# Macaron block with causal attention: narrow score tiles in plain fp32, TensorE's waits moved into its streams, value copies moved to ScalarE

### What does this kernel compute?

```python
x = x + 0.5 * ffn(layernorm(x), w_gate, w_up, w_down)
x = x + attention(layernorm(x), ln_gamma, ln_beta, w_qkv, w_out, b_out)   # 16 heads of 64, causal
x = x + 0.5 * ffn(layernorm(x), w_gate, w_up, w_down)
# attention, one batch item: x is 512 x 128
q, k, v = split(einsum('nd,ed->ne', xn, w_qkv))       # 512 x 1024 each, q * 64 ** -0.5
sim = einsum('hid,hjd->hij', q, k); sim = where(causal, -max, sim)
out = softmax(sim) @ v
y = einsum('ne,de->nd', out, w_out) + b_out
```

### What was edited?

The first query tile of every pair (`q == 0`, 128 x 128) is scored from plain fp32 copies; the other tiles keep their three products. For this VectorE writes the first 128 columns of the keys once more as fp32 (`keys_first`), and ScalarE writes the first 128 columns of the queries as fp32 in place of their split part (`queries_first`). The copy of the projected values moves from VectorE to ScalarE, the high part of the query and key weights for turns 0 and 2 moves from ScalarE to GpSimd, and `add_outputs` moves later on VectorE. On TensorE the semaphore waits that stood together at the head of a stage are placed between the products and transposes of the stage ahead, and some that another wait already covers are dropped. The two new semaphores `queries_first_ready` and `keys_first_ready` are declared beside the others (not shown).

```diff
--- before.py
+++ after.py
...
@@ -258,6 +259,11 @@
                 pool.wait_ge(wqk_hi_ready, i)
                 weights_rest(group_cols(i))
 
+            def qk_weights(i):
+                pool.wait_ge(qk_loaded[i], 16)
+                pool.tensor_copy(wqk_hi[:, group_cols(i)], wqk[:, group_cols(i)]).then_inc(wqk_hi_ready, 1)
+                qk_weights_lo(i)
+
             pool.wait_ge(constants_ready, 1)
             factors(0)
             factors(1)
@@ -299,7 +305,7 @@
                 for s in range(3 * n + 3, 3 * n + 6):
                     normalise(s)
                 if n in (0, 2):
-                    qk_weights_lo({0: 2, 2: 3}[n])
+                    qk_weights({0: 2, 2: 3}[n])
             for c in range(CHUNKS):
                 factors(2 * CHUNKS + c)
 
@@ -367,9 +373,17 @@
                 act.activation(pt[:, s % SLOTS, 0:blocks, 0:DH],
                                b_s[s % SLOTS][0][:, 0:blocks * DH].rearrange("p (b q) -> p b q", q=DH), ACT.Copy).then_inc(pt_ready[0], 1)
 
+            def queries_first(n):
+                act.wait_ge(queries_done, n - 1)
+                act.activation(q_sb[n % 2][:, 0:P], b_o[:, 0:P], ACT.Copy, scale=SM_SCALE).then_inc(queries_first_ready, 1)
+
+            def copy_values(kt):
+                act.wait_ge(values_done, kt + 1)
+                act.activation(v_sb[:, 1, kt, :], b_v[:, :], ACT.Copy).then_inc(values_copied, 1)
+
             def queries_hi(n):
                 act.wait_ge(queries_done, n - 1)
-                act.activation(q_hi[n % 2][:, :], b_o[:, :], ACT.Copy, scale=SM_SCALE).then_inc(queries_hi_ready, 1)
+                act.activation(q_hi[n % 2][:, P:], b_o[:, P:], ACT.Copy, scale=SM_SCALE).then_inc(queries_hi_ready, 1)
 
             def copy_output(n):
                 act.wait_ge(pv_done, n + 1)
@@ -409,8 +423,9 @@
                     break
                 exponentials(3 * n + 5, 0)
                 exponentials(3 * n + 5, 1)
-                if n in (0, 2):
-                    qk_weights_hi({0: 2, 2: 3}[n])
+                if n < VROUNDS:
+                    copy_values(n)
+                queries_first(n + 2)
                 queries_hi(n + 2)
             copy_probs(3 * LAST)
             exponentials(3 * LAST + 2, 0)
@@ -553,18 +568,18 @@
                 dve.wait_ge(keys_done, n - 1)
                 dve.tensor_copy(k_hi[n % 2][:, :], b_k[:, :]).then_inc(keys_hi_ready, 1)
 
+            def keys_first(n):
+                dve.wait_ge(keys_done, n - 1)
+                dve.tensor_copy(k_sb[n % 2][:, 0:P], b_k[:, 0:P]).then_inc(keys_first_ready, 1)
+
             def keys_lo(n):
                 dve.wait_ge(keys_hi_ready, n - 1)
                 dve.tensor_tensor(k_lo[n % 2][:, :], b_k[:, :], k_hi[n % 2][:, :].bitcast(FP32), ALU.subtract).then_inc(keys_lo_ready, 1)
 
             def queries_lo(n):
                 dve.wait_ge(queries_hi_ready, n - 1)
-                dve.scalar_tensor_tensor(q_lo[n % 2][:, :], b_o[:, :], SM_SCALE, q_hi[n % 2][:, :].bitcast(FP32),
+                dve.scalar_tensor_tensor(q_lo[n % 2][:, P:], b_o[:, P:], SM_SCALE, q_hi[n % 2][:, P:].bitcast(FP32),
                                          ALU.mult, ALU.subtract).then_inc(queries_lo_ready, 1)
-
-            def copy_values(kt):
-                dve.wait_ge(values_done, kt + 1)
-                dve.tensor_copy(v_sb[:, 1, kt, :], b_v[:, :]).then_inc(values_copied, 1)
 
             def add_outputs():
 
@@ -600,27 +615,25 @@
                 maxima(3 * n + 4, 0)
                 if n == LAST - 1:
                     break
+                recips(3 * n + 3, 0)
                 maxima(3 * n + 4, 1)
-                recips(3 * n + 3, 0)
+                recips(3 * n + 3, 1)
                 maxima(3 * n + 5, 0)
-                recips(3 * n + 3, 1)
                 maxima(3 * n + 5, 1)
                 recips(3 * n + 4, 0)
                 recips(3 * n + 4, 1)
                 keys_hi(n + 2)
                 recips(3 * n + 5, 0)
                 keys_lo(n + 2)
-                if n < VROUNDS:
-                    copy_values(n)
+                keys_first(n + 2)
                 recips(3 * n + 5, 1)
                 queries_lo(n + 2)
-                if n == LAST - 2:
-                    add_outputs()
             recips(3 * LAST, 0)
             maxima(3 * LAST + 1, 1)
             recips(3 * LAST, 1)
             recips(3 * LAST + 1, 0)
             recips(3 * LAST + 1, 1)
+            add_outputs()
             maxima(3 * LAST + 2, 0)
             maxima(3 * LAST + 2, 1)
             copy_probs(3 * LAST)
@@ -761,39 +774,39 @@
                 elif s == 3:
                     pe.wait_ge(early_q_ready, 3)
                     pe.wait_ge(early_k_ready, 3)
-                elif s % 3 == 0:
-                    pe.wait_ge(queries_lo_ready, n - 1)
-                    pe.wait_ge(keys_lo_ready, n - 1)
-                if s >= SLOTS:
-
-                    for ready in pt_ready:
-                        pe.wait_ge(ready, s - SLOTS + 1)
-                if n < 2:
-                    products = ((q_sb, k_sb),)
-                else:
-                    products = ((q_lo, k_hi), (q_hi, k_lo), (q_hi, k_hi))
                 for i, q in enumerate(tiles_of(s)):
+                    if n < 2 or q == 0:
+                        products = ((q_sb, k_sb),)
+                    else:
+                        products = ((q_lo, k_hi), (q_hi, k_lo), (q_hi, k_hi))
                     for j, (q_part, k_part) in enumerate(products):
                         for h in range(2):
+                            if s >= SLOTS and i == 0 and j == 0:
+
+                                pe.wait_ge(pt_ready[h], s - SLOTS + 1)
                             last = pe.matmul(b_s[s % SLOTS][h][:, block_cols(s, i)], q_part[n % 2][half(h), q * P:(q + 1) * P],
                                              k_part[n % 2][half(h), 0:(q + 1) * P], start=j == 0, stop=j == len(products) - 1)
                 last.then_inc(scores_done, 1)
 
             def transpose_probs(s):
-                blocks = cols_of(s) // P
-
-                pe.wait_ge(exps_ready, 2 * s + 2)
-                if s % 3 == 0 and 0 < s < 3 * LAST:
-
-                    pe.wait_ge(keys_lo_ready, s // 3)
-                    if s <= 3 * VROUNDS:
-                        pe.wait_ge(values_copied, s // 3)
+                n, blocks = s // 3, cols_of(s) // P
+                if s == 0 or s >= 3 * LAST:
+                    pe.wait_ge(exps_ready, 2 * s + 2)
                 for h in range(2):
                     if s == 2:
                         pe.wait_ge(first_probs_ready, h + 1)
                     else:
                         pe.wait_ge(probs_ready, 2 * (s if s < 2 else s - 1) + h + 1)
                     for b in range(blocks):
+                        if s < 3 * LAST and (h, b) == (1, 1) and s % 3 < 2:
+
+                            pe.wait_ge(exps_ready, 2 * (s + 1) + 2)
+                        if s < 3 * LAST and (h, b) == (1, 2) and s % 3 == 2 and n > 0:
+
+                            pe.wait_ge(queries_lo_ready, n)
+                        if s < 3 * LAST and (h, b) == (0, 2) and s % 3 == 2 and n > 0:
+
+                            pe.wait_ge(queries_first_ready, n)
                         for part in range(2):
                             rows, at = half(part), (h * blocks + b) * DH
                             last = pe.transpose(b_s[s % SLOTS][part][:, at:at + DH], prob[h][rows, s % SLOTS, b * P:(b + 1) * P],
@@ -826,8 +839,9 @@
 
                 n, tiles, blocks = s // 3, tiles_of(s), cols_of(s) // P
                 g = n * 2 // VGROUP
-                for ready in pt_ready:
-                    pe.wait_ge(ready, s + 1)
+                if s >= 3 * LAST - 1:
+                    for ready in pt_ready:
+                        pe.wait_ge(ready, s + 1)
                 for kt in range(tiles[-1] + 1):
                     if tiles == (0, 1):
                         src, dst = ((0, 2), (2, 3))[kt], slice(kt * P, 2 * P)
@@ -843,8 +857,6 @@
             def pair_values(n):
                 if n == 0:
                     pe.wait_ge(early_v_ready, QT)
-                else:
-                    pe.wait_ge(queries_lo_ready, n)
                 for i in range(3):
                     tiles = tiles_of(3 * n + i)
                     last = step_values(3 * n + i, b_o[:, tiles[0] * P:(tiles[-1] + 1) * P], i == 0, i == 2)
@@ -861,8 +873,19 @@
                 if n == 0:
                     pe.wait_ge(o_loaded, 16)
                 pe.wait_ge(o_ready, n + 1)
-                outputs(n, 0, chunk(b_acc, 0), start=n == 0)
-                last = outputs(n, 1, chunk(b_acc, 1), stop=n == LAST - 2)
+                for q in range(QT):
+                    if q == 1:
+
+                        pe.wait_ge(exps_ready, 2 * (3 * n + 3) + 2)
+                    if q == 2:
+
+                        pe.wait_ge(keys_lo_ready, n + 1)
+                        pe.wait_ge(keys_first_ready, n + 1)
```

(6 more changed lines are left out.)

### What did one profiled run look like?

How to read it: one execution, slowest core, us unless ns; L and a number is a source line. 1 busy time by engine, 2 the same in 40 slices (tenths; PEclk the granted TensorE clock), 3 DMA queues, 4 the chain that set the end, 5 groups by cost and what they waited for, 6 DMA issues and landing times.

```text
span 105.2 us, 2840 instructions; the slowest of 8 cores (104.5 to 105.2 us)
## 1 busy us (share of the span) xinstructions
PE 98.9 (94%) x1046; PEld 77.2 (73%) x1046; DVE 80.6 (77%) x293; ACT 69.8 (66%) x205; POOL 47.4 (45%) x89
## 2 busy tenths in 40 slices
PE   4999988999999999999999999999999899999990
PEld 1358846552758897898888889879879697876880
DVE  0566574597996999899899989989989979268561
ACT  5116904769959659866966985696696498573620
POOL 6324124669708742930883392096068053622000
PEclk9999999999999999999999999999999999999999
DMA  2898950000000000000000000000000000000002
GB/s 57 191 260 125 327 212 0 0 3 0 9 0 0 3 6 0 6 0 0 0 0 6 3 0 6 0 0 6 0 0 9 0 0 0 6 0 0 0 3 97
DMA packets 2317, 3.52 MB, mean 33 GB/s; under 512 B 384, under 2 KB 1408, under 8 KB 2304
## 3 DMA queue, kind: packets, MB, share of 16 engines
q1 hardware_dynamic: 2304, 3.34, 12.1%
HBM read 3.08 MB, written 0.26 MB: 32 GB/s over the span
## 4 chain that ended last, share of the span: by engine, by line
PE 78%; DVE 10%; ACT 6%; POOL 2%; issue 2%; DVEq 0%; ACTq 0%; POOLq 0%
PE bank L839 15%; PE bank L778 14%; PE bank L799 10%; PE bank L663 6%; PE bank L856 5%; PE bank L676 5%; PE bank L652 4%; PE bank L716 4%; ACT prob L360 4%; PE bank L751 4%; PE bank L654 3%; PE bank L653 3%; DVE bank L532 3%; PE bank L658 2%; PE bank L748 2%
## 5 line engine op out<-in xcount | busy, mean ns | idle before, releaser
L290 POOL TENSOR_SCALAR prob<-prob,rrec 128x128 f32<-128x128 f32 (+3 forms) x62 | 31.9, 535 | 32.9 <-DVE rrec L538 32.9
L360 ACT ACTIVATE prob<-bank,negm 128x128 f32<-128x128 f32 (+2 forms) x64 | 33.2, 539 | 9.0 <-DVE negm L532 9.0
L532 DVE CUSTOM_DVE_ANT_0 bank<-bank,mask 128x128 f32<-128x128 f32 (+2 forms) x64 | 29.6, 514 | 1.4 <-PE bank L778 0.9
L839 PE MATMUL bank<-pt,v 128*64 128x128 f32 (+1 forms) x288 | 19.4, 287 | 0.1
L839 PEld LDWEIGHTS bank<-pt,v 128*64 128x64 f32 x288 | 16.2, 137 | 3.5 <-issue 2.0
L367 ACT ACTIVATE pt<-bank 128x384 f32<-128x384 f32 (+1 forms) x24 | 11.9, 536 | 6.0 <-PE bank L799 6.0
L543 DVE COPY pt<-bank 128x384 f32<-128x384 f32 (+1 forms) x24 | 13.2, 596 | 2.2 <-PE bank L799 2.2
L360 ACT ACTIVATION_READ_ACCUMULATOR prob<-bank,negm 128x1 f32 x64 | 13.9, 217 | 0.0
L799 PEld LDWEIGHTS bank<-ident,prob 64*128 64x128 f32 x320 | 11.0, 139 | 2.4 <-issue 1.3
L799 PE MATMUL bank<-ident,prob 64*128 64x64 f32 x320 | 12.3, 225 | 0.2
L538 DVE RECIPROCAL rrec<-rsum 128x1 f32<-128x1 f32 (+1 forms) x48 | 7.6, 158 | 2.6 <-ACT prob L360 2.0
(11 more groups left out here) (81 smaller groups left out, 161.9 us busy)
## 6 DMA issues: line engine op xcount, KB each, us to landing
wqk<-w_qk SPq DMA_DIRECT2D x4, 256.0 KB, 7.9
wffn_i<-w_ffn SPq DMA_DIRECT2D x3, 192.0 KB, 4.8
wv<-w_v SPq DMA_DIRECT2D x2, 256.0 KB, 7.1
wo<-w_o SPq DMA_DIRECT2D x1, 512.0 KB, 7.9
xres<-x SPq DMA_DIRECT2D x2, 128.0 KB, 2.6
out<-xres SPq DMA_DIRECT2D x2, 128.0 KB, 2.0
bout<-b_out SPq DMA_DIRECT2D x1, 128.0 KB, 7.8
vec<-vectors SPq DMA_DIRECT2D x1, 1.0 KB, 6.2
```

The costliest lines, as they stand in the source:

```text
L290: last = pool.tensor_scalar(cols, cols, stat(rrec, s, i, h), 1.0, ALU.mult, ALU.mult)
L360: last = act.activation(prob[h][:, s % SLOTS, cols], b_s[s % SLOTS][h][:, cols], ACT.Exp, bias=stat(negm, s, i, h), scale=-1.0, accum_out= ...
L532: last = dve.tensor_tensor_reduce(tile, tile, mask[:, SEQ - P * (q + 1):], scale=-1.0, scalar=-MASKED, op0=ALU.add, op1=ALU.min, accum_out ...
L839: last = pe.matmul(into[half(h), dst], v_sb[:, g, kt, head * DH:(head + 1) * DH], turned.rearrange("p b q -> p (b q)"), start=start and kt ...
```

### What were the times without the change?

| what | before |
|---|---|
| time, median of 3 runs | 107.01 us (106.86 to 107.12) |
| profiled execution: its time / its span | 107.01 us / 105.2 us (cores 104.5 to 105.2) |
| busy over the span | PE 98.9, PEld 77.2, DVE 80.6, ACT 69.8, POOL 47.4 us |
| chain that ended last, by engine | PE 78%, DVE 10%, ACT 6%, POOL 2%, issue 2% |
| one turn of the loop, 55.77 to 64.83 us (9.06 us) | PE 9.03, PEld 7.86, DVE 8.26, ACT 6.72, POOL 4.50 us busy, granted clock 1.00 |
| the turn before the last pair, 74.00 to 83.00 us | PE 8.71, PEld 7.26, DVE 8.32, ACT 6.80, POOL 4.10 us busy |

### What was predicted before the run?

The prediction took TensorE to bound the loop, busy 9.03 of 9.06 us a turn. Its terms summed as 107.0 - 0.35 - 1.5 + 0.6 - 0.3 = 105.5 us, 8 in 10 between 104.3 and 107.0 us.

### Faster or slower?

The kernel needs nearly the same time, 0.45% more.

The changed kernel takes 107.46 us at the median against 107.01 us; the ratio is 1.0045, with a 95% interval from 1.0028 to 1.0061. It is slower, by about half a microsecond.

What follows compares the result with a forecast made beforehand.

Steps and rivals of the forecast that it cites:

- TensorE bounds the loop: Loop turns: TensorE is busy 9.03 of 9.06 us at full clock, so shortening its stream shortens the whole.
- The narrow tile in plain fp32: Scores of the first query tile on TensorE: 0.30 instead of 0.36 us, saving 0.06 us a turn, 0.35 us in all.
- The spread waits: TensorE pauses before values product (0.25 us) and transposes (0.20 us): 0.25 us a turn saved, 1.5 us in all.
- The key wait: Middle of output product: plain key copy lands near 62.9, asked for about 62.6; loses 0.1 us a turn, 0.6 in all.
- The output addition moved: Output addition moved past the last turn: gives back about 0.3 us.
- The slower way that the prediction named: ScalarE's copies delay queries' low part; scores wait 0.3 us a turn, ending near 108.0 us; chance of slower 0.15.

### Why was the prediction wrong?

The main cause: VectorE splits the projected keys into a high and a low part, and now copies their first 128 columns in plain fp32 as well. TensorE's wait for the low part and the plain copy was moved from ahead of the transposes into the middle of the output product, and the plain copy made what it waits for 0.2 us longer. With that wait moved to the end of the output product and nothing else touched, the kernel took 105.25 us instead of 107.43 us (before: 107.01 us). Of these 2.18 us the traces place 2.12 us: 0.20 to 0.22 us in each of the four turns with a values projection and 0.64 us in each of the two without.

The prediction gave 105.5 us, within 104.3 to 107.0 us, as a sum of four terms:

- **TensorE bounds the loop.** Right for the kernel before and, with the late key wait, for the changed one: its turns follow TensorE's stream. In the changed kernel itself the chain of the last two turns runs through VectorE's high part, reciprocal, low part and plain copy, 1.63 us in each, while VectorE as a whole had work to spare: between 28 and 83 us it stood 3.1 us waiting for the transposes ahead of its copies, against 0.7 us in the kernel before and 0.5 us with the late key wait.
- **The narrow tile in plain fp32, 0.06 us a turn, 0.35 us in all.** Right in size. With the key wait late, the kernel without plain tiles took 105.58 us and the one with them 105.25 us, a gain of 0.33 us; turns 2 to 4 are 0.05 to 0.06 us shorter.
- **The spread waits, 0.25 us a turn, 1.5 us in all.** Nearly right in size, half right in place. It was read off the pauses ahead of the values product (0.25 us) and the transposes (0.20 us). The first did not move by a hundredth when its waits were dropped. The rest compares the kernel before with the changed one with a late key wait and no plain tile, by the starts of TensorE's stretches in turns 2 to 4, medians of the cores. From the output product to the transposes 1.09 us became 0.98 us, from the transposes to the scores, where the prediction had no term, 1.37 became 1.27 us, and from the scores to the values product 2.11 became 2.08 us: 0.24 us a turn. Turn 1 gained 0.21 us, and turn 5, which had no pause ahead of its transposes, 0.13 us; with the same 0.13 us for turn 6 that is about 1.2 us in all. Of these waits only the one for the keys was moved by itself: taken from ahead of the transposes in the kernel before, it gave the first of these gains alone, 1.09 to 0.98 us.
- **The key wait, a loss of 0.1 us a turn, 0.6 us in all.** This is the step that failed: it measured 2.18 us. It was worked out on one turn, with a values projection of 0.70 us between the keys and the output product, and multiplied by six. In the last two turns that projection is missing, while VectorE's chain behind the keys (high part, reciprocal, low part, plain copy) is as long as ever, so TensorE's weight loads stopped for 0.57 us inside the output product, and the turn lost 0.64 us. In the other four the copy came about 0.1 us late and cost 0.2 us: the weight load behind the wait starts late, and the first product after it starts 0.18 us ahead of the next instead of 0.11 us. The two times that the prediction compared, the copy at 62.9 and TensorE's request at 62.6 us, are 0.3 us apart and do not give its 0.1 us; in the kernel before the eight records of the output product start at 62.40 and 0.11 us apart, so the fifth stands at 62.84 us, and 0.1 us was about the lateness that came. The profile before showed both kinds of turn; the short ones were not priced. Its rows of turn 6, VectorE's low part and TensorE's output product:

```profile
79.56 0.69 DVE L558 TENSOR_TENSOR k_lo<-bank,k_hi 128x512 fp32r<-128x512 f32 x1
79.57 1.05 PE L856 MATMUL bank<-wo,o 128*128 128x128 f32 x8
```

The low part ends at 80.25 and a plain copy of 0.28 us would end at about 80.5 us, by an estimate from these rows, while the fifth record stands at about 80.0 us.
- **The output addition moved, 0.3 us given back.** Wrong in sign. With the addition put back alone, the changed kernel fell by 0.26 us, to 107.17 us. Where it stood before, it had delayed VectorE's copy that frees the next scores' bank; where it went, it stands on the tail's own chain, with 0.69 us ahead of the last pair's maxima. In the changed kernel the old place costs only 0.13 us in the stretch of the last pair's first scores, since TensorE's pause on the keys made it late for that stretch anyway; with the key wait late it costs 0.33 us there. In that case the time fell by 0.11 us, which its interval does not tell from nothing.

The sum of the terms as measured goes from 107.0 by -0.33, about -1.2, +2.18 and about +0.26 to 107.9 us, 0.5 us above the time; the rest lies in what these terms leave out or count twice, as the stretch ahead of the first turn (0.11 us shorter) and the 0.36 us by which turn 6 had been longer than turn 5 while the addition stood there.

The slower way that the prediction named, the queries' low part coming late through ScalarE's extra copies, did not come about, though its first step did: in the four turns with a value copy VectorE waits 0.4 us for the queries' high part behind ScalarE's copies, 1.6 us in all, where it waited for none before. That wait is not on the chain. With the key wait late, turns 2 to 4 take 8.78 to 8.79 us with the value copies on ScalarE, and VectorE ends the queries' low part (at 45.30) before the transposes that its next copies wait for (45.45). Neither this move nor that of the weight copies to GpSimd was tried by itself.

### What carries over to other kernels?

A wait can be hidden under work that does not need it, but only under work that stands in front of it: put it as late in the stream as the data allows, directly ahead of the first instruction that overwrites or reads what it guards, and price it in every kind of turn, above all in those where a stage drops out. A step that is cheap by itself (here one copy of 128 columns) is priced by what waits for it, so an added copy and a moved wait have to be tried apart and together. And an operation that is moved off one chain needs a look at the chain it lands on.

### What did the runs show of the hardware that was not expected?

- The pause of TensorE's weight loads ahead of the first values product is 0.25 us with seven waits at or behind it, in the kernel before, and with none, in the changed one. It stands where products of 64 rows give way to products of 128 rows; what makes it was not tried.
- A wait that had long been met was not free at the head of a stage: the keys' low part is ready at 62.63 us and the transposes that wait for it start at 63.49 us in the kernel before, and with that one wait placed inside the output product they start 0.10 us sooner after its start (0.98 us in place of 1.09 us). Spreading the waits of the other heads as well shortened the way from the transposes to the scores by 0.10 us, did next to nothing between the scores and the values product (0.03 us), and left the pause ahead of the values product at 0.25 us.
- A wait inside a run of short products costs more than it is late: with the copy landing at 44.87 us, the eight records of the output product took 1.26 us in place of 1.05 us.
